# Causal attention: turned scores 14 steps behind and ahead of the new tile's scores in TensorE's order, masks directly behind their scores

### Which function is being tuned?

```python
def _dense_path(x, wq, wk, wv, wo, w1, w2, w3, attn_norm_w, ff_norm_w):
    ...
    scores = jnp.einsum('bqhd,bkhd->bhqk', q, k) / np.sqrt(hd).astype(np.float32)
    causal = jnp.tril(jnp.ones((s, s), bool))
    scores = jnp.where(causal, scores, jnp.finfo(scores.dtype).min)
    attn = jax.nn.softmax(scores, axis=-1)
    o = jnp.einsum('bhqk,bkhd->bqhd', attn, v).reshape(b, s, d)
    ...
```

### What was edited?

For the causal stage alone, `scores_t` runs 14 instead of 13 steps behind; in a step it now stands ahead of `scores`, and `mask_scores` comes directly after `scores`. `values` stays 3 steps behind `scores_t`, so 17 behind `scores`. ScalarE's loop uses the same lag. The stage without a mask keeps its lag and its order.

```diff
@@ -708,7 +708,7 @@
-    S_LAG, V_LAG = 13, 3
+    S_LAG, V_LAG = 14 if causal else 13, 3
@@ -1029,12 +1029,14 @@
                     for step in range(ALL_STEPS):
                         t = step - S_LAG
+                        if causal and 0 <= t < STEPS:
+                            scores_t(t)
                         if step < STEPS:
                             scores(step)
-                        if 0 <= t < STEPS:
+                            if causal:
+                                mask_scores(step)
+                        if not causal and 0 <= t < STEPS:
                             scores_t(t)
-                        if causal and step < STEPS:
-                            mask_scores(step)
                         if 0 <= t - V_LAG < STEPS:
                             values(t - V_LAG)
```

### What did one profiled run look like?

How to read it: one execution, slowest core, us unless ns; L and a number is a source line. 1 busy time by engine, 2 the same in 40 slices (tenths; PEclk the granted TensorE clock), 3 DMA queues, 4 the chain that set the end, 5 groups by cost and what they waited for, 6 DMA issues and landing times. The chain is left out here.

```text
span 1207.6 us, 35597 instructions
## 1 busy us (share of the span) xinstructions
PE 1101.9 (91%) x14750; PEld 561.1 (46%) x14750; DVE 811.0 (67%) x1312; ACT 739.9 (61%) x1464; POOL 339.9 (28%) x667
## 2 busy tenths in 40 slices
PE   6999888888989998899999999999978887899997
PEld 2344443333234443567666666666745333222222
DVE  4897468777623542367767777776726556999995
ACT  5314637777644344566766676676645374899994
POOL 0552203333225444334224233322204342100000
PEclk9999869999989999899999999999999997999999
DMA  5000044111075200411021121100110003521100
GB/s 200 1 0 1 21 138 149 54 43 30 4 137 120 69 0 1 62 73 12 8 17 11 9 17 10 10 8 8 11 8 1 0 1 86 174 78 44 43 17 36
DMA packets 134927, 51.61 MB, mean 43 GB/s; under 512 B 103968, under 2 KB 126512, under 8 KB 134256
## 3 DMA queue, kind: packets, MB, share of 16 engines
q1 hardware_dynamic: 134732, 49.32, 17.3%
q10 hardware_dynamic: 36, 0.02, 0.0%
HBM read 33.09 MB, written 15.81 MB: 40 GB/s over the span
## 5 line engine op out<-in xcount | busy, mean ns | idle before, releaser
L2482 DVE TENSOR_REDUCE re_nmax<-ps 128x1 f32<-128x512 f32 x256 | 158.9, 683 | 92.4 <-PE ps L2288 92.4
L2417 ACT ACTIVATE normed<-ps,re_nmax 128x512 f32<-128x512 f32 x256 | 158.8, 687 | 89.4 <-DVE re_nmax L2482 89.4
L2309 PE MATMUL ps<-const,normed 128*128 128x128 f32 x1024 | 146.4, 283 | 7.7 <-ACT normed L2417 4.6
L1098 ACT ACTIVATE ga_pt<-ps 128x512 f32<-128x512 f32 x256 | 139.2, 598 | 15.4 <-PE ps L983 13.8
L1194 DVE TENSOR_REDUCE ga_nmax<-ps 128x2 f32<-128x1024 f32 x128 | 146.7, 1216 | 1.5 <-PE ps L947 1.4
L2309 PEld LDWEIGHTS ps<-const,normed 128*128 128x128 f32 x1024 | 110.3, 142 | 36.0 <-ACT normed L2417 25.8
L1098 ACT ACTIVATE da_pt<-ps 128x512 f32<-128x512 f32 (+3 forms) x256 | 96.8, 435 | 44.2 <-PE ps L983 41.9
L1194 DVE TENSOR_REDUCE da_nmax<-ps 128x2 f32<-128x256 f32 (+3 forms) x128 | 101.9, 819 | 32.1 <-PE ps L958 30.9
L1657 DVE TENSOR_TENSOR ex_u<-ps,ex_s 128x512 f32<-128x512 f32 x48 | 32.8, 690 | 92.2 <-PE ps L1492 69.3
L2423 ACT ACTIVATE re_pT<-ps 128x512 f32<-128x512 f32 x128 | 76.2, 597 | 28.9 <-PE ps L2309 20.7
L2502 DVE COPY re_pT<-ps 128x512 f32<-128x512 f32 x128 | 82.3, 684 | 10.2 <-PE ps L2309 9.4
(11 more groups left out here) (398 smaller groups left out, 1989.6 us busy)
## 6 DMA issues: line engine op xcount, KB each, us to landing
ex_gates<-gates_scratch SPq DMA_DIRECT2D x4, 2048.0 KB, 16.6
da_qst<-da_stacks SPq DMA_DIRECT2D x32, 96.0 KB, 2.2
da_kst<-da_stacks SPq DMA_DIRECT2D x32, 96.0 KB, 2.3
ga_qst<-ga_stacks SPq DMA_DIRECT2D x32, 96.0 KB
ga_kst<-ga_stacks SPq DMA_DIRECT2D x32, 96.0 KB
da_stacks<-da_qkparts SPq DMA_DIRECT2D x6, 384.0 KB, 3.2
ga_stacks<-ga_qkparts SPq DMA_DIRECT2D x6, 384.0 KB, 2.7
weights<-in_weights SPq DMA_DIRECT2D x1, 2048.0 KB, 10.7
```

Source lines behind the costliest of these rows:

```text
L1098: nc.scalar.activation(pt[:, (4 * u + kt) % SLOTS, 2 * pr + par, q0:T], g.ps[:, st_bank(st_slot[t, par]), q0:T], ACT.Exp)\
L2309: last = nc.tensor.transpose(g.ps[:, bank_of("tile", s, idx), bass.ts(kt, 128)], p[:, QUAD_ORDER[idx], bass.ts(kt, 128)], g.c("ident"))
L2417: nc.scalar.activation(p[:, QUAD_ORDER[idx], :], g.ps[:, S_BANK + QUAD_ORDER[idx], :], ACT.Exp, bias=nmax[:, s % 2, idx:idx + 1]).then_inc ...
L2482: nc.vector.tensor_reduce(nmax[:, s % 2, idx:idx + 1], g.ps[:, S_BANK + quad, :], AX.X, ALU.max, negate=True).then_inc(maxed, 1)
```

### How fast was the old version?

| | before |
|---|---|
| time, median of 3 runs | 1212.96 us (1212.43 to 1216.6) |
| the profiled execution's own time | 1209.3 us |
| its span | 1207.6 us |
| TensorE / VectorE / ScalarE / GpSimd busy, share of the span | 91% / 67% / 61% / 28% |
| first and last maximum of the causal stage (start) | 155.8 and 306.8 us |
| last `values` matmul of the causal stage (start) | 327.6 us |

### What was predicted before the run?

The prediction took a 9.26 us loop per group through all engines as the bound. Saving 0.84 us over about 14 groups gives 11.8 us, less 1 us fill and drain and 1 us for another limit: 1203 us, range 1197 to 1210.

### Did it help?

New time over old: 0.9889, so faster.

The changed kernel takes 1198.38 us (median of 4 runs, 1192.63 to 1203.37) against 1212.7 us (1210.17 to 1216.6) for the kernel before, measured beside it: a ratio of 0.9889, 95% interval 0.9847 to 0.9931, so between 8 and 19 us faster.

What follows compares the result with a forecast made beforehand.

Steps and rivals of the forecast that it cites:

- What bounds the stage: Causal stage: no engine full; a loop through all engines, including the maxima's DMA and VectorE's reductions, takes 9.26 us a group.
- The new loop, 8.42 us a group: Causal stage: sixth tile leaves the DMA's loop; maxima 5.17, turned scores and mask 0.66, scores 0.34, two reductions 2.25 us.
- Another limit: Causal stage: TensorE's busy share makes 8.1 us of a group's 9.26, so another microsecond is taken off the gain.
- The sum: Whole kernel: 11.8 us over about 14 groups, less roughly 1 us fill and drain and another microsecond: about 10 us.
- fill and drain: Ends of the causal stage: the extra step of lag lengthens them by roughly 1 us.
- the last microsecond: Causal stage: the microsecond taken off the gain because the new loop comes near TensorE's limit.
- the 14 groups: Causal stage: 0.84 us less per group over about 14 of the 16 groups, 11.8 us.
- The other side: Turned scores awaiting ScalarE's PSUM banks starve VectorE: 1.2 us a group lost against 0.84 gained, about 1219 us; slower: chance 0.07.

### Why was the prediction right, and where it fell short?

The main cause: the causal stage runs in loops through all engines, one turn per group of 8 steps, and the lag of 14 takes the loop through the maxima's DMA off the pace. Before the change a group took 9.27 us and its turned scores were released by that DMA; with the lag of 14 alone a group takes 8.71 us without a wait for the DMA, and the kernel 1201.86 us (ratio 0.9928). What the lag shortens is the way from a group's first turned scores to the turn of the next maxima on TensorE: 5.54 us before, 4.62 us with the lag alone, 4.53 us after. The new order then takes a further 0.32 us off, to 8.39 us, but only because the lag is there: with the new order and lag 13 a group takes 9.21 us, and TensorE waits 0.86 us for the DMA in each. Over the 15 intervals between the stage's 16 splits of maxima a group gains 0.85 us on average, 12.8 us, and the last split does come 12.7 us earlier; the measured gain is 1.1% (0.7 to 1.5%).

*What bounds the stage.* The prediction said that no engine is full and that a loop of 9.26 us sets the pace: three reductions on VectorE, 5.17 us for splitting, turning, copying and loading the maxima, then turned scores, mask and the reduction again. That a loop with this DMA in it set the pace was right; its way through VectorE was not the one that counted. The pieces of any chain of rows add up to its period, so a sum of 9.26 us alone proves nothing: no piece may lie ready and wait. In the kernel before, one did:

```profile
239.05 0.39 PE L983 MATMUL ps<-da_qst,da_kst 51*128 51x512 bf16 x2 [0.26 <-DMA da_qst<-da_mrows]
...
243.15 0.62 PE L1002 MATMUL ps<-da_pt,v 128*9 128x256 f32 x8 [0.40 <-ACT wide L1118]
...
243.85 0.48 DVE L1185 TENSOR_TENSOR da_mparts<-da_mrest,da_mparts 128x16 bf16<-128x16 f32 x1
...
244.59 0.39 PE L969 MATMUL ps<-identb,da_mparts 128*12 128x128 bf16 x4
```

The split (L1185) was ready at 244.33, and the turn (L969) came 0.26 us later without a wait for VectorE, where in a run with the new order and a lag of 15 it follows the split by 0.05 us. It stood in TensorE's line behind the first `values` (the group's first matmuls with V, L1002), and these had waited for ScalarE's copy of the previous group's output (`wide`). So two ways led from the turned scores to the turn, within about 0.2 us of each other, and the one through ScalarE was the longer. A run tells them apart: with the masks directly behind their scores at lag 13 the sixth tile leaves VectorE's way, just as the prediction wanted it, and the split is ready 4.71 us behind the turned scores instead of 5.28. Still the turn comes 5.97 us behind them instead of 5.54, and the group takes 9.72 us. The lag of 14 shortens both ways: after the change the split is ready 4.30 us behind the turned scores, and the turn stands in the same step as the first `values`, 0.43 us behind them instead of 1.44.

*The new loop, 8.42 us a group.* The prediction said that the mask and the reduction of a group's sixth tile leave the DMA's loop, so that it shrinks to 8.42 us. The size was right (8.39 measured), the reason for it only half. After the change the DMA no longer ends a wait, but for one of 0.3 us between 176 and 300 us. From the end of the maxima's copy to the released turned scores the kernel before took 2.72 us (245.60 to 248.32); behind the copy that ends at 247.13 this puts the landing at about 249.85, an estimate, while TensorE reaches the turned scores at 249.98 by its own line. With a lag of 15 and, in ScalarE's program, the output copy moved ahead of the maxima's copy, the same estimate leaves the DMA 1.2 us of slack, and a group still takes 8.42 us. So two loops of nearly the same length now meet, and that the sum of the one hit the length of the other to 0.03 us is luck.

*"Another limit".* The prediction took it from TensorE's busy share, 8.1 us a group, and took off one microsecond for it. The limit is a second loop, without the DMA: ScalarE's exponentials of the first three turned tiles (six activations, 3.04 us) and, behind them in its program, the copy of the previous group's output, for which the first `values` wait; then the turn, masks and reductions up to the next turned scores. What shows it is lag 15: there the output copy comes behind the maxima's copy, the values start at 5.01 instead of 4.10 us behind the turned scores, a group takes 9.05 us and the kernel 1209.75 us, as slow as before (ratio 1.0); with only these two copies exchanged it is 8.42 us and 1196.16 us (ratio 0.9897). The wait after the change is printed as one for GpSimd, whose selection ended at 245.57; by the code the first values wait for two earlier selections and for the output copy, which ended at 245.54.

*Why the parts don't add up.* Before, the second loop had little left: without the wait for the DMA a group would have been about 9.0 us (9.27 less 0.26, an estimate). With the order alone it would be about 8.35 us (9.21 less 0.86, an estimate that no run tested), hidden behind the DMA. With the lag alone the DMA is hidden and a group takes 8.71 us: 0.23 of the 0.32 us that are missing lie where the scores of a seventh tile still stand ahead of the turned scores (0.67 us from the sixth tile's scores to the turned scores, 0.44 with both parts), the other 0.09 us between the turned scores and the first `values`. So the order needs the lag, while the lag brings two thirds without the order.

*Masks directly behind their scores* are worth nothing by themselves: with that alone, at lag 13, the kernel took 1215.41 us, slower than before (ratio 1.0037).

*The sum.* Forecast were 11.8 us for the groups, one microsecond back for fill and drain, one more for the other limit: about 10 us, 1203 us. In the profiles the stage gained 12.7 us up to its last split and gave 0.9 us back in the drain, so 11.8 us. The terms that fell short are the last microsecond, which wasn't lost, and the 14 groups, where 15 intervals gain. The medians differ by 14.3 us, to 1198.38 us; the 2.5 us beyond the stage are within what the total varies by, and no run ties them to the change.

*The other side.* The prediction named turned scores that wait for ScalarE's banks and now hold back scores and mask. It priced this at 1.2 us a group. The wait did come, 18.8 us instead of 6.0 between 176 and 300 us, but VectorE's wait for masks still fell from 21.7 to 12.0 us: it was starved less, not more.

### What carries over to other kernels?

In a software pipeline over several engines, follow each loop in time before moving anything: start at one instruction and go by what releases it until the same instruction of the next round. The pieces always add up to the period; what counts is that none of them was ready early. Where one was (here the split, 0.26 us before its turn), another way, through another engine, sets the pace. A lag that hides a DMA pays only until the next loop, and one step more can cost all of it, when two small copies trade places on an in-order engine: after each change of lag, look at what the waiting engine's program puts ahead of the instruction that releases the loop. Where a change has two parts, a part that brings next to nothing alone (here the order, 9.27 to 9.21 us a group) may still be worth something on top of the other (8.71 to 8.39).

### What was not expected of the hardware?

When ScalarE issued one small DMA in each group (the kernel before, with the second of the two maxima DMAs moved to ScalarE), it stood idle for 0.80 us between the copy that the DMA sends and the next exponential, more than the wait of 0.26 us for the DMA that this took from TensorE. The Trainium skill says in "DMA: Bandwidth & Descriptors", section "Issuing engines are not separate DMA queues", that initiating DMAs on several engines only saves the time to initiate them, usually small beside the DMA. Here the 0.80 us (0.72 us for the issue itself and the wait for its own copy) is not small beside the 2.72 us that passed in the kernel before from the end of this copy to the turned scores that its DMA released. It lies in the loop, and a group got 0.41 us longer (9.68 against 9.27).

Matmuls can follow each other more closely than their rows last: in the run with the new order alone, scores started 0.23 us behind the turned scores (241.15 and 240.92), whose row lasts 0.39 us. My forecast for that run, 9.6 us a group where it took 9.21, added the whole row of the scores (0.34 us) and was 0.2 us too long by it; the other 0.2 us came from a shorter way of the maxima to the turned scores (4.98 us for 5.17).
